# Sixteen loads in flight, squares and norms spread between units, and a last row range finished by row blocks

### Which function is being tuned?

```python
def _layernorm(x, axis=-1, eps=1e-05):
    m = jnp.mean(x, axis=axis, keepdims=True)
    v = jnp.var(x, axis=axis, keepdims=True)
    return (x - m) / jnp.sqrt(v + eps)
...
    def _L0_gnn_ref(user_feat, item_feat, adj, W_item, b_item, W_user, b_user):
        ...
        h = item_feat @ W_item.T + b_item          # 10000 x 128
        b = user_feat @ W_user.T + b_user          # 10000 x 128
        return jax.nn.relu(adj @ h + b)            # adj: 10000 x 10000
    x = _layernorm(x + _L0_gnn_ref(x, L0_gnn_item_feat, adj, ...), axis=-1)
```

### Which lines change?

Up to 16 loads of chunks may be in flight instead of 8, within the same ring. The centring of the second range moves one unit ahead (`SUM_END`). The squares of a finished range, one instruction per row block of up to 128 rows, no longer stand together behind one unit but singly behind the 4th to 7th unit of the next range (`SQUARE_END`), with the root behind the last of them, and VectorE's scaling stands behind the 8th unit for the first range and the 7th for the second. In the last range, `y`, the centring and the squares go by row blocks with a wait for each; its centred blocks lie in two buffers of PSUM, the second in `ps_h`; VectorE scales the first block and ScalarE the second.

```diff
-LOADS = 8
+LOADS = 16
...
-SUM_END = [1, 2]
-NORM_END = [4, 8]
+SUM_END = [1, 1]
+SQUARE_END = [[4, 5, 6, 7], [4, 5, 6, 7]]
+NORM_END = [8, 7]
+LAST = len(RANGES) - 1
...
+        def centred(s, k, n):
+            return ps_h[k][0:n, 0, :] if s == LAST and k else ps_y[s][0:n, k, :]
...
-                sp.wait_ge(o_ready, s + 1)
+                sp.wait_ge(o_ready, s + (len(row_blocks(s)) if s == LAST else 1))
...
             def centre_rows(s):
                 pe.wait_ge(consts_ready, 1)
-                pe.wait_ge(y_ready, s + 1)
-                for q, n in row_blocks(s):
+                if s < LAST:
+                    pe.wait_ge(y_ready, s + 1)
+                for k, (q, n) in enumerate(row_blocks(s)):
                     at = RANGES[s][0] + q
-                    last = nc.tensor.matmul(ps_y[s][0:n, q // P, :], y[:, at:at + n], centre[:, :],
-                                            start=True, stop=True)
-                last.then_inc(y_centred, 1)
+                    if s == LAST:
+                        pe.wait_ge(y_ready, s + k + 1)
+                    nc.tensor.matmul(centred(s, k, n), y[:, at:at + n], centre[:, :],
+                                     start=True, stop=True).then_inc(y_centred, 1)
...
-            def spread(s):
-                act.wait_ge(y_centred, s + 1)
-                for q, n in row_blocks(s):
-                    last = nc.scalar.activation(squares[0:n, q // P, :], ps_y[s][0:n, q // P, :], ACT.Square,
-                                                accum_out=sum_sq[0:n, s, q // P:q // P + 1])
-                last.then_inc(sum_sq_ready, 1)
+            def square(s, k):
+                q, n = row_blocks(s)[k]
+                before = k if s == LAST else len(row_blocks(s)) - 1
+                act.wait_ge(y_centred, sum(len(row_blocks(r)) for r in range(s)) + before + 1)
+                last = nc.scalar.activation(squares[0:n, k, :], centred(s, k, n), ACT.Square,
+                                            accum_out=sum_sq[0:n, s, k:k + 1])
+                if k == len(row_blocks(s)) - 1:
+                    last.then_inc(sum_sq_ready, 1)
+
+            def deviation(s):
                 act.wait_ge(sum_sq_ready, s + 1)
...
             for u in TAIL_UNITS:
                 split(u)
-                for s in range(len(RANGES) - 1):
-                    if u == min(LAST_UNIT[s] + NORM_END[s], LAST_UNIT[s + 1]):
-                        spread(s)
-            spread(len(RANGES) - 1)
+                for s in range(LAST):
+                    for k in range(len(row_blocks(s))):
+                        if u == LAST_UNIT[s] + SQUARE_END[s][k]:
+                            square(s, k)
+                    if u == LAST_UNIT[s] + SQUARE_END[s][-1]:
+                        deviation(s)
+            for k in range(len(row_blocks(LAST))):
+                square(LAST, k)
+            deviation(LAST)
+            act.wait_ge(rstd_ready, LAST + 1)
+            for k, (q, n) in list(enumerate(row_blocks(LAST)))[1:]:
+                nc.scalar.activation(o[0:n, LAST, k, :], centred(LAST, k, n), ACT.Copy,
+                                     scale=rstd[0:n, LAST, k:k + 1]).then_inc(o_ready, 1)
...
                 dve.wait_ge(unit_used, LAST_UNIT[s] + 1)
-                nc.vector.scalar_tensor_tensor(out=y[:, first:first + rows], in0=acc[s][:, 0:rows],
-                                               scalar=b_user_col, in1=x_t[:, first:first + rows],
-                                               op0=ALU.add, op1=ALU.max).then_inc(y_ready, 1)
+                for q, n in [(0, rows)] if s < LAST else row_blocks(s):
+                    nc.vector.scalar_tensor_tensor(out=y[:, first + q:first + q + n], in0=acc[s][:, q:q + n],
+                                                   scalar=b_user_col, in1=x_t[:, first + q:first + q + n],
+                                                   op0=ALU.add, op1=ALU.max).then_inc(y_ready, 1)
...
-                for q0, q1, n in row_parts(s):
+                for q0, q1, n in row_parts(s) if s < LAST else [(0, 1, P)]:
```

### What did one profiled run look like?

How to read it: one execution, slowest core, us unless ns; L and a number is a source line. 1 busy time by engine, 2 the same in 40 slices (tenths; PEclk the granted TensorE clock), 3 DMA queues, 4 the chain that set the end, 5 groups by cost and what they waited for, 6 DMA issues and landing times.

```text
span 186.1 us, 2431 instructions; the slowest of 8 cores (184.3 to 186.1 us)
## 1 busy us (share of the span) xinstructions
PE 170.5 (92%) x903; PEld 142.9 (77%) x903; DVE 141.9 (76%) x145; ACT 112.5 (60%) x135; POOL 1.1 (1%) x8
## 2 busy tenths in 40 slices
PE   7508999999999999999999989999999999999961
PEld 2408878888888888888878868888888776777951
DVE  0262776897978978898599868898988877979941
ACT  3131696666646754776566567767676757689441
POOL 2000000000000000000000000000000000000000
PEclk9855889999999999999999999999999999999995
DMA  5999999999999999999999999999999999998702
GB/s 96 279 314 335 342 329 317 345 331 340 328 341 315 338 361 325 324 333 341 329 340 334 334 333 336 322 329 335 331 332 321 339 326 327 340 326 254 190 5 83
DMA packets 12163, 56.75 MB, mean 305 GB/s; under 512 B 1286, under 2 KB 2664, under 8 KB 9080
## 3 DMA queue, kind: packets, MB, share of 16 engines
q1 hardware_dynamic: 12152, 56.60, 92.3%
HBM read 55.96 MB, written 0.64 MB: 304 GB/s over the span
## 4 chain that ended last, share of the span: by engine, by line
DMA 59%; PE 21%; DVE 11%; ACT 6%; SPq 1%; issue 1%; ACTq 0%
DMA raw<-adj_t 53%; PE acc L344 15%; DVE adj_lo L470 9%; DMA items<-item_t 6%; PE ps_h L323 5%; ACT adj_hi L412 3%; ACT squares L418 1%; PE acc L356 1%; DVE o L491 1%; SPq L266 1%; ACT std L423 1%; PE ps_y L365 0%; DVE h_sum L454 0%; DVE rstd L486 0%; SPq L279 0%
## 5 line engine op out<-in xcount | busy, mean ns | idle before, releaser
L470 DVE TENSOR_TENSOR adj_lo<-raw,adj_hi 128x1250 fp32r<-128x1250 f32 (+4 forms) x87 | 113.8, 1337 | 17.3 <-ACT adj_hi L412 16.9
L412 ACT CAST adj_hi<-raw 128x1250 fp32r<-128x1250 f32 (+4 forms) x87 | 96.2, 1140 | 46.7 <-DMA raw<-adj_t 46.5
L344 PE MATMUL acc<-adj_hi,h_lo 128*128 128x496 f32 (+3 forms) x237 | 61.7, 363 | 1.3 <-ACT adj_hi L412 1.1
L344 PE MATMUL acc<-adj_lo,h_hi 128*128 128x496 f32 (+3 forms) x237 | 61.3, 362 | 0.1
L344 PE MATMUL acc<-adj_hi,h_hi 128*128 128x496 f32 (+3 forms) x237 | 59.7, 355 | 0.0
L344 PEld LDWEIGHTS acc<-adj_lo,h_hi 128*128 128x128 f32 (+1 forms) x237 | 39.6, 191 | 9.4 <-DVE adj_lo L470 4.0
L344 PEld LDWEIGHTS acc<-adj_hi,h_lo 128*128 128x128 f32 (+1 forms) x237 | 39.9, 192 | 8.0 <-issue 2.7
L344 PEld LDWEIGHTS acc<-adj_hi,h_hi 128*128 128x128 f32 (+1 forms) x237 | 40.2, 191 | 6.0
L323 PE MATMUL ps_h<-item_side,items 128*128 128x128 f32 (+1 forms) x158 | 23.4, 297 | 7.2 <-DMA items<-item_t 7.2
L323 PEld LDWEIGHTS ps_h<-item_side,items 128*128 128x128 f32 (+1 forms) x158 | 21.4, 208 | 9.4 <-DMA items<-item_t 5.5
L454 DVE TENSOR_TENSOR h_sum<-ps_h,item_side 128x512 f32<-128x512 f32 (+2 forms) x21 | 13.8, 655 | 17.3 <-PE ps_h L323 17.3
(11 more groups left out here) (16 smaller groups left out, 7.8 us busy)
## 6 DMA issues: line engine op xcount, KB each, us to landing
raw<-adj_t SPq DMA_DIRECT2D x24, 1250.0 KB, 24.5
raw<-adj_t SPq DMA_DIRECT2D x14, 625.0 KB, 14.0
items<-item_t SPq DMA_DIRECT2D x8, 512.0 KB, 21.1
raw<-adj_t SPq DMA_DIRECT2D x8, 498.0 KB, 11.7
raw<-adj_t SPq DMA_DIRECT2D x8, 496.0 KB, 9.6
raw<-adj_t SPq DMA_DIRECT2D x8, 256.0 KB, 6.0
user_side<-user_consts SPq DMA_DIRECT2D x1, 689.5 KB, 8.9
items<-item_t SPq DMA_DIRECT2D x2, 256.0 KB, 12.3
```

Of the source, the lines that this page charges most:

```text
L344: last = nc.tensor.matmul(acc[s][:, 0:rows], weights[0:unit.parts, h_slot, unit.b0 + b, :], moving[0:unit.parts, at:at + rows], start=not ...
L412: nc.scalar.copy(split_of(adj_hi, u), raw_of(unit)).then_inc(hi_ready, 1)
L470: nc.vector.tensor_tensor(split_of(adj_lo, u), raw_of(UNITS[u]), split_of(adj_hi, u).bitcast(FP32), ALU.subtract).then_inc(lo_ready, 1)
```

### What were the times without the change?

| | us |
|---|---|
| time, median of 3 runs | 186.7 (186.36 to 187.09) |
| span of the profiled execution, slowest core (core 2) | 186.1 |
| spans of all 8 cores in it | 184.3 to 186.1 |
| TensorE busy | 170.5 (92%) |
| VectorE busy | 141.9 (76%) |
| ScalarE busy | 112.5 (60%) |
| DMA in the chain that ended last | 59% |

### Did it help?

The kernel now needs 0.74% more time.

The changed kernel took 188.04 us (median of 11 runs, 187.12 to 189.19) against 186.5 us before (11 runs, 185.9 to 187.38): a ratio of 1.0074, 95% interval 1.0052 to 1.0096. It is slower. Neither shows a gain. What differs between the two comparisons is mostly the time of the kernel before.

A forecast was written before the change was run, and what follows sets the result against it. Transfers bound most of the run, and work behind the last product sets the end; 1.2 + 0.4 + 0.4 - 0.25 - 0.2 = about 1.6 us gained, so 185.1 us, range 184.0 to 186.2 us.

The forecast's parts named there:

- More loads in flight have nothing to fill in the middle of the run: From 100 to 120 us the DMA engines are already busy for 0.99 of the time at 334 GB/s; no gain there.
- The wait for the last piece is off the path: ScalarE waits 2.77 us for the last piece; bringing it sooner was claimed not to move the end.
- Up to 1.2 us ahead of the last residual leaves the path: Normalising the second range, moved between earlier units, no longer delays VectorE's last residual: gain up to 1.2 us.
- TensorE's stop of 0.43 us for a remainder goes: TensorE's stop for VectorE, put down to normalising the first range in one lump, disappears: gain 0.4 us.
- The end by row blocks gives 0.4 us: In the last range half the squares run beside the other block's centring and two engines share scaling: gain 0.4 us.
- The earlier centring costs TensorE some 0.25 us: TensorE may wait for the second range's centring, moved earlier: loss of some 0.25 us.
- The last remainder, behind the second range's scaling, may hold up the last third of the last unit by some 0.2 us: VectorE computes the last remainder only after the second range's 0.76 us scaling, delaying the last product: loss some 0.2 us.
- the way that the kernel took: Rival: ScalarE stands at the second range's first square until 175.3 us, last product stops: 187.7 us; slower given 0.06.
- Its reading that TensorE runs without a break behind 168.3 us: After its 0.43 us stop for VectorE, TensorE multiplies without a break from 168.3 us to the last product's end, 179.63 us.

The follow-up runs named there:

- the first comparison: The changed kernel timed against the kernel before: 188.04 us against 186.5 us, ratio 1.0074.
- the second comparison: The same unaltered pair timed again later, beside two follow-up kernels: changed kernel 188.34 us, kernel before 187.94 us, ratio 1.0014.

### Why was the prediction wrong?

The forecast was a gain of some 1.6 us, to 185.1 us; the changed kernel took 188.04 us. The main cause: the change moved the centring, squares, root and scaling of a finished range to new places between the next units, and there this work stands ahead of casts and remainders that TensorE still needed, in engines that take their instructions in order. With 8 loads and the last range finished by row blocks, the kernel took 188.84 us with the new places and 187.48 us with the old ones, timed side by side. In the kernel before, a core takes 17.13 us on average from the landing of the second range's last piece but one to its end; in the changed kernel 17.71 us, on every core within 0.03 us. With the places of before put back, 16 loads and the end by row blocks kept, it took 16.27 us, and 187.66 us in all, a ratio of 0.9984 to the kernel before.

Point by point, as the prediction had it:

- *More loads in flight have nothing to fill in the middle of the run.* Right. With 16 loads as the only change the kernel took 187.76 us, against 187.85 us for the kernel before beside it, and in the changed kernel the middle of the run still has 334 GB/s at a DMA share of 0.99.
- *The wait for the last piece is off the path.* Wrong, though the sum had no term for it. TensorE had other work meanwhile, but the last residual stood behind the last cast by way of the squares, the root and the scaling. With 16 loads as the only change the last piece landed at 175.6 instead of 176.2 us on average, and the wait ahead of the last residual fell from 0.33 to 0.04 us. With the new places, the end by row blocks and 8 loads it was 0.04 us too (0.32 us with that end alone), so the loads and the places each take it away. The chain that ended last in the kernel before (core 2: start us, us, what) runs through that load:

```profile
171.54 6.16 DMA raw<-adj_t
...
177.72 0.62 ACT adj_hi L412
178.34 1.05 ACT squares L418 x8
```

- *Up to 1.2 us ahead of the last residual leaves the path.* Mis-sized. The wait does go, but it was 1.2 us only on the slowest core of the one profiled execution, whose last piece landed at 177.70 us. Over its eight cores it was 0.33 us on average, and on five cores 0.04 us. Core 1 before (timeline) shows how most of it looked: the product ends at 179.23 + 0.39 = 179.62 us and the residual starts at 179.66 us.

```profile
179.23 0.39 PE L344 MATMUL acc<-adj_lo,h_hi 128*128 128x256 f32 x2
179.66 0.48 DVE L478 SCALAR_TENSOR_TENSOR y<-acc,user_side 128x256 f32<-128x256 f32 x1 [1.30 <-PE acc L344]
```

- *TensorE's stop of 0.43 us for a remainder goes.* Wrong. Core 5 after has four such stops of TensorE's weight loads from 165 us on, 1.7 us in all: two in the second range's last units, one in the third range's first unit and one at the last product. Over the cores they add up to between 0.4 and 1.8 us, against 0 to 0.7 us before.
- *The end by row blocks gives 0.4 us.* Right: from the last residual to the end, 4.80 us against 5.21 us, and the kernel with this part alone took 187.48 against 187.85 us (ratio 0.9970, 0.9952 to 0.9988).
- *The earlier centring costs TensorE some 0.25 us.* Right in size on core 5, where it waited 0.23 us for VectorE at 174.81 us.
- *The last remainder, behind the second range's scaling, may hold up the last third of the last unit by some 0.2 us.* This is the step that failed. From the second range's residual to the end of the last product it is 7.46 us on every core, against 6.51 us before: 0.95 us. ScalarE stops for the centring of the second range (2.62 us on core 5, 1.5 to 2.6 us over the cores), then three casts, four squares and the root follow in a row, then VectorE's scaling, and only then the last remainder. At the last product itself TensorE's weight load waits only 0.37 us on core 5, since by then it had been held up already, among others for 0.54 us in the third range's first unit; the chain through ScalarE and VectorE sets the end. With the second range's places put back in the changed kernel the stretch was 6.29 us.
- *Not in the sum at all:* the first range's squares, root and scaling delay VectorE before the second range's residual, 5.41 us from the landing against 5.08 us: 0.33 us. With the first range's places put back in the changed kernel it was 5.10 us.

With the measured sizes the sum turns: gains of 0.29 us (the wait ahead of the last residual) and 0.41 us (the end), losses of 0.95 and 0.33 us, together 0.58 us slower, which is 17.71 - 17.13. The stops of TensorE and its wait at the centring lie inside these stretches. The prediction did name the way that the kernel took, with ScalarE standing at the first square of the second range and 187.7 us, but gave a slower kernel a chance of 0.06 only. Its reading that TensorE runs without a break behind 168.3 us was one of the old order, in which ScalarE did not wait for a centring between two casts.

What stays open is the size. 0.58 us is 0.3%, between the 0.74% of the first comparison and the 0.14% of the second. Those 0.58 us come from one profiled execution of each kernel; over all runs of the second comparison the mean span of the cores is 185.83 us against 185.04 us before, 0.79 us longer. The changed kernel took nearly the same in both comparisons (188.04 and 188.34 us, though with mean spans of 184.87 and 185.83 us); the kernel before took 186.5 us in the first and 187.9 us in the experiments, and no run shows why.

### What carries over to other kernels?

Work on a finished part, put between the pieces of the next one, must not wait for an engine that lags behind: where a producer runs ahead of its consumer, an instruction that waits for the consumer's result stops every later piece behind it, so ask of each inserted instruction when its input is ready and what stands behind it in the same list. Read a wait that is to be removed on all cores, not only on the slowest core of one execution: here it was 1.2 us on that core, which got its last piece latest, and 0.04 us on five of the eight. And when several parts are changed together, time them one by one: here the end by row blocks is worth 0.3%, and the new places beside it lose more than twice that.

### What did the hardware show beyond that?

A load has landed only with the last of its 16 semaphore increments: on core 2 before, the last piece's last increment came at 177.70 us and its cast started at 177.72 us. With more loads in flight these increments lie further apart. The 16 increments of one load, over the 23 loads ahead of the last one and all cores, lie 4.2 us apart on average in the kernel before, 5.1 us with 16 loads as the only change and 5.2 us in the changed kernel, with the same 334 GB/s and DMA share of 0.99 from 100 to 120 us before and after. On core 5 of the changed kernel the last piece's first increment came at 170.44 us and its last at 175.23 us. The Trainium skill ("DMA: Bandwidth & Descriptors", section "Why a DMA increments its semaphore by 16 and not by 1") says that the engines of one transfer finish independently and that only the full 16 mean that all data has landed; the trace agrees, with these 4.79 us.
